# DLRM tower on one core: x's buffer freed earlier in the prologue, cold rows turned ahead of the fourth couple, and a wait between the two one-hots of a piece

## What was changed

In the prologue, eight of the ten tables are staged in other buffers than x: tables 0 and 1, then 6 and 7, then 8 and 9 in the buffers of pairs and of gram, tables 2 and 3 in the part of cold_rows for the second half; x holds tables 4 and 5 only. ACT stores a couple's hot products as soon as these two are split, PE turns the first cold rows ahead of the fourth couple, and the hot ids come couple by couple. The gathers of the second half of the first supertile wait until four tables are split. In every piece, in the prologue and in the loop, DVE waits for its first one-hot to be complete before the second one starts.

```diff
@@ -55,13 +55,15 @@
 X_PS = [slice(0, 2), slice(6, 8)]
-FIRST_X_PS = [X_PS[0], X_PS[1], slice(2, 4), slice(4, 6), X_PS[0]]
+FIRST_X_PS = [slice(2, 4), slice(4, 6), X_PS[0], X_PS[1], X_PS[0]]
 COLD_PS = [[3, 4, 2, 5], [3, 2, 4, 5]]
...
-STAGES = 6
+SPLIT_AHEAD = [0, 0, 0, 0, 0, 0, 1, 2, 7, 8]
+X_STAGED = [4, 5]
...
 def pair_start(col):
...
@@ -128,7 +130,11 @@
         table_size = HOT_CHUNKS * DIM
-        staged = [x_cols[0:HOT_ROWS, (t % STAGES) * table_size:(t % STAGES + 1) * table_size] for t in range(len(HOT))]
+        late_rows = cold_rows[0:HOT_ROWS, 1].rearrange("p s d -> p (s d)")
+        in_turn = [buffer[0:HOT_ROWS, 0:table_size] for buffer in (pairs_or_weighed, gram_or_hidden)]
+        staged = in_turn + [late_rows[:, k * table_size:(k + 1) * table_size] for k in range(2)]
+        staged += [x_cols[0:HOT_ROWS, k * table_size:(k + 1) * table_size] for k in range(len(X_STAGED))]
+        staged += in_turn + in_turn
         w2_staged = pairs_or_weighed[:, 0:N1 * HIDDEN2].rearrange("p (c n) -> p c n", c=N1)
...
@@ -178,44 +187,46 @@
             def load_dense(i):
...
-            def load_hot_ids(i, part):
+            def hot_ids_of(i, ts):
+                src = hot_ids[i:i + 1, ts.start * SUPER:ts.stop * SUPER].rearrange("o n -> (o n)").partition_broadcast(128)
+                return hot_index[:, ts, :].rearrange("p t b -> p (t b)"), src
+            def load_hot_ids(n, part):
+                sp.wait_ge(onehot_ready, (n - 1) * PIECES + (EARLY_PIECES, PIECES)[part])
                 ts = (slice(0, EARLY_TABLES), slice(EARLY_TABLES, len(HOT)))[part]
-                load_hot_ids_of(i, part, ts)
-
-            def load_hot_ids_of(i, part, ts):
-                src = hot_ids[i:i + 1, ts.start * SUPER:ts.stop * SUPER].rearrange("o n -> (o n)").partition_broadcast(128)
-                sp.dma_start(hot_index[:, ts, :].rearrange("p t b -> p (t b)"), src).then_inc(hot_ids_loaded[part], 16)
+                sp.dma_start(*hot_ids_of(n, ts)).then_inc(hot_ids_loaded[part], 16)
             def load_table(t):
-                if t >= STAGES:
-                    sp.wait_ge(lo_ready, t - STAGES + 1)
+                if SPLIT_AHEAD[t]:
+                    sp.wait_ge(lo_ready, SPLIT_AHEAD[t])
                 rows = tables[HOT[t]].rearrange("(p c) d -> p (c d)", c=HOT_CHUNKS)
...
             sp.dma_start(index[:, 0, :], ids[:, 0, :]).then_inc(ids_loaded[0], 16)
-            load_hot_ids_of(0, 2, slice(0, 2))
-            load_table(0)
-            load_table(1)
-            load_hot_ids_of(0, 0, slice(2, EARLY_TABLES))
-            sp.dma_start(index[:, 1:SUPERS, :], ids[:, 1:SUPERS, :]).then_inc(ids_loaded[1], 16)
-            for t in range(2, STAGES):
-                load_table(t)
-            load_hot_ids(0, 1)
-            for t in range(STAGES, len(HOT)):
-                load_table(t)
-            load_dense(0)
-            for dst, src in ((w3_sb[:, :], w_3), (bias_2[:, :], b2)):
-                sp.dma_start(dst, src).then_inc(small_weights_loaded, 16)
+            for a in range(COUPLES):
+                sp.dma_start(*hot_ids_of(0, slice(2 * a, 2 * a + 2))).then_inc(first_hot_ids_loaded[a], 16)
+                if a == COUPLES - 1:
+                    load_dense(0)
+                    sp.dma_start(index[:, 1:SUPERS, :], ids[:, 1:SUPERS, :]).then_inc(ids_loaded[1], 16)
+                    for dst, src in ((w3_sb[:, :], w_3), (bias_2[:, :], b2)):
+                        sp.dma_start(dst, src).then_inc(small_weights_loaded, 16)
+                load_table(2 * a)
+                load_table(2 * a + 1)
+            load_hot_ids(1, 0)
+            sp.wait_ge(lo_ready, len(HOT) - 1)
             sp.dma_start(w2_staged, w_2).then_inc(weights_staged[0], 16)
+            sp.wait_ge(lo_ready, len(HOT))
             for part in (slice(0, 112), slice(112, CHUNK + 1)):
                 sp.dma_start(wp_staged[part], w_pairs[part]).then_inc(weights_staged[1], 16)
+            load_hot_ids(1, 1)
             for n in range(1, SUPERS):
-                sp.wait_ge(onehot_ready, (n - 1) * PIECES + EARLY_PIECES)
-                load_hot_ids(n, 0)
-                sp.wait_ge(onehot_ready, n * PIECES)
-                load_hot_ids(n, 1)
+                if n > 1:
+                    load_hot_ids(n, 0)
+                    load_hot_ids(n, 1)
                 if n == 1:
...
@@ -242,6 +253,9 @@
                 for h in range(HALVES):
+                    if i == 0 and h == 1:
+                        pool.wait_ge(lo_ready, 4)
                     for b in range(N_COLD):
...
@@ -316,10 +330,14 @@
-            def store_cold(i, h):
-                for m in range(h * N_COLD, (h + 1) * N_COLD, 2):
+            def split_table(t):
+                act.wait_ge(table_loaded[t], 2 * 16)
+                act.activation(hot_hi[:, t].rearrange("p c d -> p (c d)"), staged[t], ACT.Copy).then_inc(hi_ready, 1)
+            def store_cold(i, *banks):
+                for m in banks:
                     act.wait_ge(cold_turned, i * COLD_TURNS + m + 1)
-                    act.activation(*cold_store(m), ACT.Copy).then_inc(cold_stored_act, 1)
+                    act.activation(*cold_store(m), ACT.Copy).then_inc(cold_stored[m % 2], 1)
             def place_dense(i):
...
@@ -344,9 +362,9 @@
                 if not first:
-                    store_cold(i, 0)
+                    store_cold(i, 0, 2)
                 act.activation(dense_hi[:, :], dense_rows[:, :], ACT.Copy).then_inc(dense_split[0], 1)
-                store_cold(i, 1)
+                store_cold(i, N_COLD, N_COLD + 2)
                 if not last:
...
@@ -381,18 +399,24 @@
             act.memzero(y[:, :]).then_inc(y_stored, 1)
-            for t in range(len(HOT)):
-                act.wait_ge(table_loaded[t], 2 * 16)
-                act.activation(hot_hi[:, t].rearrange("p c d -> p (c d)"), staged[t], ACT.Copy).then_inc(hi_ready, 1)
-
-            act.wait_ge(lo_ready, len(HOT))
+            for t in range(7):
+                split_table(t)
+            act.wait_ge(lo_ready, X_STAGED[-1] + 1)
+            store_hot(0, 0, True)
+            split_table(7)
+            store_hot(0, 1, True)
             place_dense(0)
-            for a in range(COUPLES - 1):
-                store_hot(0, a, True)
+            store_hot(0, 2, True)
+            store_cold(0, 0, 1)
+            split_table(8)
+            store_cold(0, 2)
+            split_table(9)
+            store_cold(0, 3)
+            store_hot(0, 3, True)
             split_high(0)
+            store_hot(0, 4, True)
             split_high(1)
-            store_hot(0, COUPLES - 1, True)
-            store_cold(0, 0)
             split_high(2)
...
@@ -416,12 +440,13 @@
             def make_onehot(n, first, *pieces):
...
                     a, k = divmod(g, PIECES_OF_COUPLE)
-                    if g == 0 and first:
-                        dve.wait_ge(hot_ids_loaded[2], 16)
-                    elif g == (PIECES_OF_COUPLE if first else 0):
-                        dve.wait_ge(hot_ids_loaded[0], (n + 1) * 16)
-                    if g == EARLY_PIECES:
-                        dve.wait_ge(hot_ids_loaded[1], (n + 1) * 16)
+                    if first:
+                        if k == 0:
+                            dve.wait_ge(first_hot_ids_loaded[a], 16)
+                    elif g == 0:
+                        dve.wait_ge(hot_ids_loaded[0], n * 16)
+                    elif g == EARLY_PIECES:
+                        dve.wait_ge(hot_ids_loaded[1], n * 16)
                     if not first or g >= RING:
...
@@ -431,14 +456,19 @@
                         c = k * PIECE_CHUNKS + e
+                        if e:
+                            dve.wait_ge(first_chunk_ready, n * PIECES + g + 1)
                         done = dve.tensor_scalar(onehot[:, g % RING, e].rearrange("p t b -> p (t b)"), both,
                                                  row_number[0:HOT_ROWS, c:c + 1], None, ALU.is_equal)
+                        if e == 0:
+                            done.then_inc(first_chunk_ready, 1)
                     done.then_inc(onehot_ready, 1)
...
             def store_cold(i, h):
...
                     dve.wait_ge(cold_turned, i * COLD_TURNS + m + 1)
-                    dve.tensor_copy(*cold_store(m)).then_inc(cold_stored_dve, 1)
+                    dve.tensor_copy(*cold_store(m)).then_inc(cold_stored[m % 2], 1)
             def supertile(i, first, last):
                 def onehots(*pieces):
...
@@ -457,6 +487,8 @@
                 onehots(4)
+                if first:
+                    split_low_weights(2)
                 dve.wait_ge(dense_split[0], i + 1)
...
@@ -515,19 +547,21 @@
             dve.wait_ge(row_number_ready, 1)
-            for a in range(COUPLES):
+            make_onehot(0, True, 0, 1, 2, 3)
+            split_low(0)
+            split_low(1)
+            for a in range(1, COUPLES):
                 split_low(2 * a)
...
```

(28 more changed lines are left out.)

## The computation

```python
e = jnp.stack([tbl_0[ids[:, 0]], ..., tbl_25[ids[:, 25]]], axis=1)      # 2048 x 26 x 128
combined = jnp.concatenate([dense[:, None, :], e], axis=1)              # 2048 x 27 x 128
interactions = jnp.einsum('bfd,bgd->bfg', combined, combined)[:, IU0, IU1]   # 351 pairs
z = jnp.concatenate([dense, interactions], axis=1)
h = jnp.concatenate([z, dense], axis=1)
h = jnp.maximum(h @ W_top1 + b_top1, 0.0)                               # 607 -> 512
h = jnp.maximum(h @ W_top2 + b_top2, 0.0)                               # 512 -> 256
y = h @ W_top3                                                          # 256 -> 1
```

## Baseline

| what | value |
|---|---|
| median of 3 runs | 372.4 us (370.47 to 372.53) |
| profiled execution | 367.87 us, its span 366.1 us |
| busy PE / DVE / ACT / POOL | 324.6 / 251.9 / 142.3 / 264.2 us |
| PE busy, 140 to 180 us of the span | 39.22 us of 40 |
| POOL busy, 140 to 180 us | 30.66 us in 31 instructions |
| DVE busy, 10 to 50 us | 7.88, 9.36, 9.57, 7.66 us in each 10 us |
| first dot products on the chain that ended last | 53.87 us |
| granted PE clock, 40 to 60 us / 60 to 340 us | 0.83 / 1.00 |

### Its profile

One profiled execution on the slowest core, in us unless ns is written; L12 is line 12 of the kernel. 1 busy time (PEld: TensorE's weight loads), 2 busy tenths in 40 slices (PEclk: granted clock), 3 DMA queues, 4 the chain that ended last, 5 costly groups with the idle time before them and its releaser, 6 DMA issues.

```text
span 366.1 us, 14502 instructions
## 1 busy us (share of the span) xinstructions
PE 324.6 (89%) x6292; PEld 310.7 (85%) x6292; DVE 251.9 (69%) x552; ACT 142.3 (39%) x295; POOL 264.2 (72%) x263
## 2 busy tenths in 40 slices
PE   0567658899999999999999999999999999999677
PEld 0567657799889998899889998999889998999466
DVE  1889788567769487667769587667768686862542
ACT  2234742432336152432335252523344342524432
POOL 6877787777677777777777777777777777777500
PEclk9999898999999999999999999999999999999999
DMA  7999832233214232233214222323223322112100
GB/s 167 274 260 256 250 116 66 54 136 111 55 50 136 58 99 65 63 123 107 65 50 136 79 79 65 95 92 100 65 57 129 103 61 59 50 50 56 44 0 1
DMA packets 14494, 35.55 MB, mean 97 GB/s; under 512 B 5432, under 2 KB 6584, under 8 KB 14480
## 3 DMA queue, kind: packets, MB, share of 16 engines
q0 software_dynamic: 8192, 16.79, 17.5%
q1 hardware_dynamic: 6288, 18.57, 17.3%
HBM read 35.34 MB, written 0.01 MB: 97 GB/s over the span
## 4 chain that ended last, share of the span: by engine, by line
PE 58%; POOL 18%; issue 10%; DVE 5%; DMA 4%; ACT 3%; SPq 1%; POOLq 0%; DVEq 0%
PE ps L558 27%; POOL cold_rows L251 18%; PE ps L607 10%; PE ps L592 5%; PE ps L565 5%; PE ps L566 5%; PE ps L570 5%; DVE onehot L434 3%; DMA x_cols<-tbl_dram 3%; DVE hot_lo L407 1%; ACT x_cols L317 1%; PE ps L633 1%; SPq L194 1%; DMA cold_rows<-tbl_dram,index 1%; PE ps L683 0%
## 5 line engine op out<-in xcount | busy, mean ns | idle before, releaser
L251 POOL DMA_INDIRECT cold_rows<-tbl_dram,index x256 | 263.3, 1029 | 80.5 <-issue 77.1
L558 PE MATMUL ps<-onehot,hot_hi 125*128 125x256 f32 x640 | 163.5, 293 | 22.1 <-DVE onehot L434 19.1
L558 PE MATMUL ps<-onehot,hot_lo 125*128 125x256 f32 x640 | 159.4, 286 | 0.0
L434 DVE TENSOR_SCALAR onehot<-hot_index,row_number 125x512 fp32r<-125x512 int32 x320 | 149.2, 508 | 10.6 <-PE ps L558 4.7
L558 PEld LDWEIGHTS ps<-onehot,hot_hi 125*128 125x128 f32 x640 | 125.0, 195 | 24.4 <-issue 13.9
L558 PEld LDWEIGHTS ps<-onehot,hot_lo 125*128 125x128 f32 x640 | 125.2, 196 | 0.0
L607 PE MATMUL ps<-x_cols 128*26 128x26 f32 x4096 | 55.2, 194 | 14.4 <-issue 5.9
L607 PEld LDWEIGHTS ps<-x_cols 128*26 128x26 f32 x4096 | 45.6, 105 | 24.7 <-issue 21.6
L317 ACT ACTIVATE x_cols<-ps 128x512 f32<-128x512 f32 x40 | 49.0, 1242 | 36.4 <-PE ps L558 36.4
L322 ACT ACTIVATE x_cols<-ps 128x512 f32<-128x512 f32 x32 | 37.0, 1272 | 44.5 <-PE ps L592 44.5
L441 DVE COPY x_cols<-ps 128x512 f32<-128x512 f32 x32 | 36.3, 1222 | 9.8 <-PE ps L592 9.8
(11 more groups left out here) (55 smaller groups left out, 261.5 us busy)
## 6 DMA issues: line engine op xcount, KB each, us to landing
hot_index<-hot_ids_dram SPq DMA_DIRECT2D x7, 768.0 KB
hot_index<-hot_ids_dram SPq DMA_DIRECT2D x9, 512.0 KB, 4.2
x_cols<-tbl_dram SPq DMA_DIRECT2D x10, 448.0 KB
cold_rows<-tbl_dram,index POOLq DMA_INDIRECT x256
dense_rows<-dense_dram SPq DMA_DIRECT2D x8, 128.0 KB
gram_or_hidden<-w_pairs_dram SPq DMA_DIRECT2D x1, 672.0 KB
x_cols<-tbl_dram SPq DMA_DIRECT2D x10, 52.0 KB
pairs_or_weighed<-w_dram SPq DMA_DIRECT2D x1, 512.0 KB, 15.6
```

The source lines that it names most:

```text
L251: pool.indirect_dma_start(cold_rows[:, h, slot, :], None, tables[COLD[slot]], bass.IndirectOffsetOnAxis(ap=index[:, i, at:at + 1], axis=0) ...
L434: done = dve.tensor_scalar(onehot[:, g % RING, e].rearrange("p t b -> p (t b)"), both, row_number[0:HOT_ROWS, c:c + 1], None, ALU.is_equal)
L558: done = pe.matmul(o, part[:, 2 * a + t, c, :], onehot[:, g % RING, e, t, :], start=c == 0 and part is hot_hi, stop=c == HOT_CHUNKS - 1 an ...
```

## Forecast, written ahead of the run

POOL's gathers were taken to bound the kernel, PE close behind. POOL gains 1.5 + 7 us, PE can follow for 4.5 + 2 or so, so the end moves about 6 us, from 372.4 to 366.5 us; range 360 to 374.

## Timing with the edit

Run time went down by 1.2%.

| what | before | after |
|---|---|---|
| median | 372.46 us (8 runs, 370.18 to 373.22) | 367.33 us (8 runs, 364.67 to 369.39) |
| ratio to before | | 0.9879, 95% interval 0.9843 to 0.9915 |
| profiled execution, its span | 367.87, 366.1 us | 367.09, 365.3 us |
| last gather starts | 344.23 us | 337.57 us |
| first dot products start | 53.87 us | 53.88 us |

Their spans differ by 0.8 us, the medians by 5.1. So the profiles are good for durations and for who waits for whom, and the medians for the size of the gain. The granted clock of TensorE goes with this: its mean was 0.988 over before's profiled execution, and of 19 other runs of that kernel the three at 0.984 or more took 368.41 to 370.11 us, the six at 0.977 took 370.13 to 372.81.

A forecast was written before the change was run, and what follows sets the result against it.

The forecast's parts named there:

- What bounded the kernel: Whole kernel: POOL's 256 gathers, 1.029 us and about 0.30 us of issue each, some 340 us; PE nearly as loaded.
- 4 to 5 us to spare at the last supertile: Last supertile: by the chain, PE has some 4 to 5 us to spare there.
- That the wait lets POOL in: Gathers beside one-hots: about 2 us a supertile are lost; the wait gives back about half, 7 to 8 us with the prologue.
- The price on DVE: DVE's one-hots: a piece grows by about 0.2 us, a supertile by 4, mostly hidden in 11 us idle of 40.
- it eats most of what the earlier one-hots save: Prologue, DVE nearly always busy: the wait's price takes most of the 6 to 8 us from earlier one-hots and stores.
- What an earlier start of PE is worth: POOL's single wait for PE, at 93.76 us: an earlier start of PE alone is worth about 1.5 us.
- That PE's dot products start 1 to 5 us earlier: End of the prologue: PE's start of dot products was put 1 to 5 us earlier.
- the 6 to 8 us: Prologue: what earlier one-hots and earlier stores would save, before the wait's price on DVE.
- The sum: Whole kernel: POOL gains 1.5 + 7, PE can follow for 4.5 + 2 or so; end moves about 6 us.
- The route by POOL: Loop and prologue: the wait between one-hots decides, by letting POOL's gathers in sooner, 7 to 8 us.

## Afterwards

### Why the prediction was right, and which of its terms were off

The main cause of the gain is the wait between the two one-hots inside the loop. Put alone into the loop of the old kernel it took the time to 366.76 us, a ratio of 0.9879 (0.9836 to 0.9921), which is the ratio of the whole change (0.9879). With that wait in place, the rearranged prologue adds nothing that is clear of the noise, either with the wait in the prologue's own twenty pieces too (0.9879) or without it (0.9863). By itself, without any of these waits, it gave 0.9923. So the two gains do not add up; why, no run here shows.

**What bounded the kernel: right.** The forecast said that POOL's unbroken row of 256 gathers, at 1.029 us and 0.30 us of issue each, set the end, with PE close behind. With the wait the last gather starts 6.7 us earlier (337.57 against 344.23 us), POOL leaves the chain that ended last, and PE holds 80% of it. PE was closer behind than the forecast's 4 to 5 us to spare at the last supertile: with POOL off the chain that supertile became 2.5 us shorter (below).

**That the wait lets POOL in: right, and a little more than was said.** The forecast gave back about half of what gathers lose beside DVE, 7 to 8 us. Measured were 12 us over all 256 gathers (48 ns each). From the gather that waits for PE to the last one POOL's row became 9.2 us shorter (344.23 - 93.76 = 250.47 us before, 337.57 - 96.28 = 241.29 after); it began 2.5 us later, which leaves the 6.7 us. The three spacings of the one-hots make a series: with no wait between them a gather takes 1101 ns in the mean and the kernel 387.77 us; with a wait after every second one-hot 1029 ns and 372 us; with a wait after each 981 ns and 367 us (986 ns and 366.8 us with the old prologue, its pieces left as they were). In the loop the gathers beside a run of ten one-hots took up to 1.15 us before and 0.95 after. The Trainium skill, "SBUF — State Buffer", section "Who interferes with whom", says that VectorE's tensor_scalar can run in a two-port mode, that it then contends with GpSimd for one shared pair of ports, and that whoever issues first holds the pair for the whole instruction. The trace agrees that a gather is held up beside one-hots; the mode of these one-hots no run here shows. It shows more than that sentence: beside ten one-hots that followed each other without a wait, 0.41 us each, one gather lasted 3.96 us, so the end of an instruction alone did not let it in, and with a wait after each the gathers there took 0.95 us.

**The price on DVE: right in size, and hidden in the loop.** A piece was to grow by 0.2 us (the forecast's own rows, 0.56 us for a one-hot alone and 4.98 for ten, give 0.12); ten one-hots in a row went from 4.98 to 5.83 us, 0.17 us a piece. In the loop, between the second dot products of supertiles 1 and 7, the time still fell from 242.0 to 238.6 us. About 2.5 us of that fall are the last supertile, which had to wait for the last gathers (from the transpose after the second dot products of supertile 6 to that of supertile 7: 351.17 - 312.19 = 38.98 us before, 350.38 - 313.86 = 36.52 after). Between supertiles 1 and 5 one supertile went from 40.80 to 40.42 us, 1.5 us over the four; the one between 5 and 6 took 0.6 us more (39.84 and 40.42). In those four the dot products of a half take 3.77 us after and 4.02 before by the chain of waits; why, no run here shows. With the new prologue and no wait one of these supertiles took 40.83 us, with the old prologue and the wait in the loop 40.40, so this part of the fall is the wait's too, but it did not come through the last gathers.

**In the prologue the same wait is no bargain.** The forecast said that it eats most of what the earlier one-hots save. Shown for the old prologue: with the wait everywhere the ratio is 0.9995, with the wait in the loop only 0.9879, so twenty waits in the prologue cost about 1.2%, some 4 us, as much as the loop's 140 bring. There DVE's subtractions and one-hots lie on the chain, and the first dot products began at 57.94 us with these waits, at 56.09 without. That is only 1.9 us; by the second dot products of supertile 1 it was 5.5 (117.02 and 111.55 us to their transpose). Between the two the granted clock was lower with the waits, 0.91 against 1.00 from 60 to 100 us, and it had fallen before: PE idled for about 3 us, and then, at 0.50, the chain has

```profile
44.05 6.69 PE ps L563 x32
```

Whether the waits bring the lower clock or only this execution had it is not shown: its mean clock, 0.968, was as low as in any of that kernel's ten runs. In the new prologue the same step moved the median from 365.77 to 367.33 us, which is not clear of the noise.

**What an earlier start of PE is worth: probably put too low.** The forecast took 1.5 us, from the single wait of POOL for PE in the profile of before. The rearranged prologue without the wait, with gathers as slow as before (1025 ns), was worth 2.9 us (0.9923 of 372 us); the interval, 1.5 to 4.2 us, just reaches the forecast. The 1.5 us came from one execution well below the median: 367.87 us, where the median is 372.5. With the new prologue and gathers as slow as before, POOL waited 5.4 us for PE at the same place. That before's median run also waits longer there fits, but no trace shows such a run.

**That PE's dot products start 1 to 5 us earlier: not seen between the two profiles, seen like for like.** They begin at 53.88 us after, at 53.87 in before's profile. But the old prologue, unchanged, began them at 56.09 us in the kernel with the wait in the loop only. With waits in the prologue they began at 57.94 us with the old one and at 53.88 with the new, without such waits at 53.87 and 56.09 with the old and at 52.59 and 52.52 with the new. So the new prologue saved 1.3 to 4.1 us, not the 6 to 8 us that the forecast took ahead of the price of the waits. One reason for the small gain is in the trace after. The fifth couple's tables come late, since they are staged in buffers that must be split first; PE idles, and its granted clock then falls to 0.50, the 1.2 GHz level. By the windows after (length in us, PE busy, PEld, DVE, ACT, POOL, granted clock, DMA share, GB/s):

```profile
40.00:44.00 4.00, 0.03 (x1) 0.07 (x1) 2.52 (x5) 3.15 (x4) 3.08 (x4) 0.83 0.99 322
44.00:48.00 4.00, 4.00 (x19) 4.00 (x20) 3.54 (x7) 1.06 (x1) 3.08 (x4) 0.50 0.75 218
48.00:52.00 4.00, 2.65 (x16) 2.45 (x16) 3.79 (x7) 1.53 (x2) 3.39 (x3) 0.82 0.59 183
```

And by the chain of waits after, the couple's 32 products on the chain took 6.48 us, where 16 take 1.90 at the full clock:

```profile
34.24 6.17 DMA gram_or_hidden<-tbl_dram
...
43.97 6.48 PE ps L592 x32
...
62.53 1.90 PE ps L592 x16
```

That is 6.48 - 2 x 1.90 = 2.7 us lost to the clock. The old prologue with the wait in the loop had a granted clock of 1.00 over the same 12 us; it had 0.62 from 56 to 60 us. With the wait everywhere the old prologue had 0.50 from 44 to 48 us as well, so such a drop is not the new prologue's alone.

**The sum.** 366.5 us was forecast, 367.33 measured. The route by POOL was the right one, but that the number came so close is in part luck. PE could follow for 2.5 us at the last supertile and not 4.5, and an earlier start of PE, put at 2 us in the sum, does not show between the two profiles; dot products that became shorter in the loop, which the forecast did not have, made up for some of it. By the two profiles the loop accounts for 3.4 us of the 5.1 between the medians; where the rest came from, no pair of profiles shows.

### What to carry to other kernels

When GpSimd issues gathers without a pause beside VectorE, count the gathers above their undisturbed time (here 0.95 us): a wait that makes VectorE pause between short operations can be worth more than its own price, as long as VectorE has idle time at that place. Put such a wait only where the gatherer is the limit; in a stretch where VectorE itself is the chain, leave it out. And take the slack between two balanced engines from an execution near the median: here the profile of before lay 4.6 us below it, and its 1.5 us of slack was probably too little.

### What the runs showed of the hardware that was not expected

- One-hots of 512 elements run at 0.41 us each with no wait between them, at 0.50 with a wait after every second, at 0.58 with a wait after each; the fastest VectorE gave the slowest kernel, 387.77 us.
- A subtraction with both inputs in SBUF held a gather up in every kernel (1.89 us against 0.95). The section of the Trainium skill's "SBUF — State Buffer" named above has such an operation contend with GpSimd's reads, and infers that it does not hold up descriptor writing; for these indirect gathers the measurement decides, and they are held up.
- A TensorE that idled for some 3 to 5 us before the last couple of the prologue then had a granted clock of 0.50 for 4 us and more, in the profiles of all three kernels with the new prologue and of the old prologue with the wait everywhere.
